# One attention kernel, and where TensorE's program holds the products of probabilities with values

## The edit

Only the steps of six entries of TensorE's list change. Group 0's four parts stand together in step 13 (33), group 1's in step 4 (44); before, they stood in steps 9, 9, 12, 13 and 18, 19, 2, 4. The other engines' lists stay as they are.

```diff
 PE_JOBS = [(-20, "x", 0), (-17, "qk", 0), (-17, "qk", 1), (-15, "qk", 2), (-10, "qk", 3), (11, "max", 0),
-           (13, "v", 0), (16, "v", 1), (21, "max", 1), (29, "mix", 0), (29, "mix", 1), (32, "mix", 2),
-           (33, "mix", 3), (38, "mix", 4), (39, "mix", 5), (42, "mix", 6), (44, "mix", 7), (47, "y", 0),
+           (13, "v", 0), (16, "v", 1), (21, "max", 1), (33, "mix", 0), (33, "mix", 1), (33, "mix", 2),
+           (33, "mix", 3), (44, "mix", 4), (44, "mix", 5), (44, "mix", 6), (44, "mix", 7), (47, "y", 0),
            (54, "ft", 0), (57, "fo", 0)]
```

## What the kernel has to compute

```python
y = tanh(concat(emb1[x // 128], emb2[x % 128]) @ W.T + b)
# attention on layernorm(h)
q, k, v = heads(x @ Wq), heads(x @ Wk), heads(x @ Wv)       # 8 heads of 32
wei = einsum('bhtd,bhsd->bhts', q, k) / sqrt(32) + slope[h] * (s - t)
wei = softmax(where(s <= t, wei, -inf))
out = einsum('bhts,bhsd->bhtd', wei, v).reshape(B, T, 256) @ Wo + bo
h = h + out
h = h + layernorm(h) @ weight.T + bias
```

## Where the time went without the edit

| what | value |
|---|---|
| time, median of 3 | 1032.0 us (1031.73 to 1033.17) |
| span of the profiled execution | 1029.3 us |
| TensorE (PE) busy | 903.5 us, 88% |
| VectorE (DVE) busy | 765.0 us, 74% |
| ScalarE (ACT) busy | 699.9 us, 68% |
| GpSimd (POOL) busy | 692.7 us, 67% |
| PE's share of the chain that ended last | 71%; issue 10%, DVE 8%, ACT 5% |
| `o_bank` products, L936 | 15% of the chain, 197.7 us busy in 2048 instructions |

### Profiler output for the unedited kernel

How to read it: one execution, slowest core, us unless ns; L and a number is a source line. 1 busy time by engine, 2 the same in 40 slices (tenths; PEclk the granted TensorE clock), 3 DMA queues, 4 the chain that set the end, 5 groups by cost and what they waited for, 6 DMA issues and landing times.

```text
span 1029.3 us, 27039 instructions
## 1 busy us (share of the span) xinstructions
PE 903.5 (88%) x7495; PEld 637.8 (62%) x7495; DVE 765.0 (74%) x3072; ACT 699.9 (68%) x1540; POOL 692.7 (67%) x839
## 2 busy tenths in 40 slices
PE   2768999989989898998989898998989899899985
PEld 2656666656656565666657566665656566566653
DVE  3448888868778686877868687886868778688762
ACT  3335787867857576875758677675868767577673
POOL 7003888876858587785868678585868858588850
PEclk8867999999989898998989899898989989899997
DMA  5636555555535454552545455354545535455400
GB/s 189 214 83 144 135 125 124 126 119 119 123 79 129 92 124 111 128 124 69 129 102 124 100 129 128 74 124 103 124 95 129 129 77 123 109 124 115 99 8 11
DMA packets 84776, 116.18 MB, mean 113 GB/s; under 512 B 30852, under 2 KB 34500, under 8 KB 83908
## 3 DMA queue, kind: packets, MB, share of 16 engines
q1 hardware_dynamic: 84680, 115.25, 47.6%
HBM read 9.09 MB, written 4.26 MB: 13 GB/s over the span
## 4 chain that ended last, share of the span: by engine, by line
PE 71%; issue 10%; DVE 8%; ACT 5%; SPq 2%; DMA 2%; DVEq 1%; ACTq 0%; POOL 0%; POOLq 0%
PE m_bank L901 18%; PE o_bank L936 15%; PE s_bank L919 14%; PE l_bank L949 6%; PE b_bank L1002 5%; DVE unused L724 3%; PE a_bank L981 3%; PE b_bank L1021 3%; ACT log_sum L576 2%; ACT probs L536 2%; PE a_bank L970 2%; PE a_bank L971 2%; DVE nm_parts L738 2%; SPq L404 1%; PE b_bank L1012 1%
## 5 line engine op out<-in xcount | busy, mean ns | idle before, releaser
L724 DVE CUSTOM_DVE_ANT_0 unused<-m_bank,causal 128x512 bf16<-128x512 f32 (+3 forms) x1024 | 457.2, 484 | 127.6 <-PE m_bank L901 105.7
L536 ACT ACTIVATE probs<-s_bank 128x512 f32<-128x512 f32 x640 | 370.4, 597 | 101.6 <-PE s_bank L919 98.4
L462 POOL TENSOR_SCALAR_AFFINE_SELECT probs<-probs 128x640 f32<-128x640 f32 (+2 forms) x384 | 173.0, 482 | 281.2 <-ACT probs L536 280.9
L901 PE MATMUL m_bank<-stack 98*128 98x512 f32 (+3 forms) x1024 | 313.8, 369 | 26.7 <-DVE row_max L724 18.1
L919 PE MATMUL s_bank<-stack 100*128 100x512 f32 (+3 forms) x1024 | 279.1, 335 | 20.4 <-ACT probs L536 20.3
L901 PEld LDWEIGHTS m_bank<-stack 98*128 98x128 f32 x1024 | 181.8, 198 | 172.8 <-DVE row_max L724 76.8
L343 POOL TENSOR_TENSOR tail<-probs 128x768 f32<-128x768 f32 x124 | 227.1, 1832 | 10.3
L919 PEld LDWEIGHTS s_bank<-stack 100*128 100x128 f32 x1024 | 189.6, 197 | 45.4 <-issue 18.2
L936 PE MATMUL o_bank<-probs,values 128*32 128x512 f32 (+3 forms) x2048 | 197.7, 460 | 2.1 <-DVE mixed L767 2.1
L346 POOL TENSOR_TENSOR tail<-tail,probs 128x512 f32<-128x512 f32 x124 | 159.0, 1282 | 9.7
L349 POOL TENSOR_TENSOR tail<-tail,probs 128x256 f32<-128x256 f32 x124 | 90.7, 731 | 9.7
(11 more groups left out here) (104 smaller groups left out, 1146.6 us busy)
## 6 DMA issues: line engine op xcount, KB each, us to landing
stack<-nat SPq DMA_DIRECT2D x768, 128.0 KB, 2.3
stack<-codes_scratch SPq DMA_DIRECT2D x3, 2048.0 KB, 9.7
out_dram<-out_sb SPq DMA_DIRECT2D x32, 128.0 KB, 2.2
probs<-codes_scratch SPq DMA_DIRECT2D x4, 256.0 KB, 6.7
probs<-codes_scratch SPq DMA_DIRECT2D x1, 1024.0 KB, 11.8
stack<-nm_rows SPq DMA_DIRECT2D x64, 16.0 KB
probs<-in_L_attn_Wq_dram SPq DMA_DIRECT2D x2, 64.0 KB, 4.4
probs<-in_L_attn_Wk_dram SPq DMA_DIRECT2D x2, 64.0 KB, 3.7
```

What stands on the lines that cost most here:

```text
L462: ins = pool.affine_select(out=part, in_=part, compare_op=ALU.is_ge, fill=0.0, base=0, pattern=[[0, width], [1, P]], channel_multiplier=-1)
L536: act.activation(probs[:, g, half, k, :], s_bank[idx % 2][:], ACT.Exp).then_inc(exp_done, 1)
L724: ins = dve.tensor_tensor_reduce(out=unused[:, r % 2, col:col + extent * P], in0=src[:, col:col + extent * P], in1=causal[:, SEQ - extent ...
L901: ins = pe.matmul(dst[:, col:col + extent * P], st[0:ALIBI_ROWS, 0, head, diag:diag + P], st[0:ALIBI_ROWS, 1, head, 0:extent * P], start=T ...
```

## On the chip

The kernel now needs 9.9% more time.

The changed kernel takes 1137.97 us (median of 4, 1128.89 to 1151.92), the kernel before 1031.88 us: slower by a factor of 1.0989 (95% interval 1.092 to 1.1058). The factor leaves out the slowest execution, 1151.92 us, over 1.5% above the fastest; it is also the profiled one (span 1149.1 us), so sums read from the trace lie about 1% above the median.

The account below looks back on a forecast made before the run. TensorE was taken to bound the kernel, only just ahead of VectorE. First group's net 0.7 us and second's 0 to 0.5, less merged places' saving, left about 0.4 us a row, times 32: +13 us, 1045 us, range 1015 to 1070.

Parts of the forecast that it names:

- steps 9 to 12 shorten by about 0.7 us: First group's early places: losing 2.5 us of TensorE's work saves only about 0.7 us, since VectorE has little idle time.
- net 0.7 us a row: First group: VectorE idles about 2 us at the 3.5 us block, where it waited 0.62 us; net loss 0.7 us.
- The second group: Block at step 4: costs as much as VectorE's 1.17 us wait returned from earlier places, or 0 to 0.5 us more.
- What the merged places save: Five returns to the score products disappear per row, 0.14 us each, 0.7 us a row at most.
- The strongest way to the other side: VectorE keeps up from slack elsewhere, returns saved count fully: 32 x 0.7 = 22 us, ending at 1010 us; 0.25 for faster.

## Afterwards

### Why the prediction was wrong

It forecast a slower kernel, 1045 us in a range up to 1070 us; measured were 1138 us. The direction was right, and VectorE does wait behind the block, as it said. What TensorE would do at the places that the products left, the size of the block's cost, the saving from merged places and the clock were not.

- The main cause of the measured outcome: the products left places where TensorE could do nothing else, since VectorE sets the pace there, and came to a place where both engines' next work stands behind them. Behind the output projection VectorE must add the residual and take statistics before it frees the score bank of step 8, and TensorE stands 0.89 us where it multiplied before. In the kernel's page TensorE's wait for VectorE ahead of these products grew from 18.1 to 83.6 us. With group 0's products moved alone the kernel took 1108.8 us; with only their first part (1.1 us of work) back in step 9 it took 1060.5 us. With all parts one step apart, late but never in a block, it still took 1091.7 us: over half of the loss comes from leaving the early places, the rest from standing in one block. And a redundant copy of the first part in step 9, 0.9 us more work, left the stretch from the output projection to the second transposes at the 12.0 us that it took without the copy.
- The main step that failed is the one for the first group: "steps 9 to 12 shorten by about 0.7 us" and "net 0.7 us a row". From the output projection to step 13's products the kernel before took 8.79 us; the changed one took 8.28 us in 5 of the 22 rows and 8.86 us or more in the others, so 2.5 us less work brought 0.5 us or nothing. From there to the second transposes it took 3.73 us instead of 1.58 us, 2.15 us more: the parts cost nearly their full length again. The forecast had 1.4 us for this, from a wait of VectorE of about 2 us where it had been 0.62 us; measured were 2.50 us. So the whole stretch took 1.6 or 2.2 us more in rows without a fall of the clock, 1.98 us on average, where 0.7 us was forecast. What was wrong in it is that a tenth of idle time, an average over 8.5 us, was taken as time that could be won. Of VectorE's 0.88 us there, 0.62 us lay behind the last products, and hardly any near step 9.
- The second group, "0 to 0.5 us": with group 1 moved alone a row of the loop took 0.52 us more, and the kernel 1054.7 us. The size was right, at its upper end, but partly by a wait that the forecast did not have: 0.87 us came back between the linear layer and the next transposes, and the stretch with the block took 1.7 us more in one row and 1.0 in the next. VectorE's wait of 1.17 us at the early place was gone, as forecast, and in one row behind the block it waited 2.68 us where it had waited 0.50 us. Why so little came back: 2.0 us of products were gone, but the transposes now waited for ScalarE's layer norm, 0.93 us in a row of the changed kernel.
- "What the merged places save", 0.7 us a row at most, of which the sum used about 0.5: not found. Over step 7 to 14 TensorE was busy 10.37 us with three places and 10.60 us with one, both at a clock of 1.00, and 10.43 us with two (three parts in step 9, 1046.4 us in all). The term came from a misread row: 0.51 us is a product of 512 columns, and the 0.37 us beside it a mean over 512, 384, 256 and 128 columns. Those of 512 columns alone took 0.50 us on average in the kernel before, in all their places:

```profile
L901 PE MATMUL m_bank<-stack 98*128 98x512 f32 x256 | 128.5, 502 | 24.3 <-DVE row_max L724 15.8 <-DMA stack<-stack 7.2
```

- TensorE's clock was no term of the sum. In the kernel before it was granted 1.00 throughout that stretch. In the changed kernel it fell to 0.50 there in 10 of 22 rows, after waits of about 0.88, 0.49 and 0.58 us at steps 10, 12 and 13, and in one of them the block took 4.71 instead of 3.16 us. Seven rows had the same three waits and no fall; five had only the first two, and there it never fell. Those with a fall took 14.2 us against 12.36 us for the others, 0.85 us a row on average, some 27 us over 32 rows (an estimate from these means). With the first part back in step 9 the waits were 0.27 and 0.57 us and no row fell; with the redundant copy there, 0.48 and 0.59 us, 4 rows fell; with the parts one step apart one row fell that had only the wait at step 10. So the falls go with such short waits; which row falls stays open. The Trainium skill, page "TensorE: Matmul & The Clock Gate", section "A second HAM failure mode: psum-queue depth-cycling", describes something like it for another kernel, in bf16: frequent short idle times between groups of matmuls, as PSUM banks are cycled, make the clock go back and forth between its two levels. The trace agrees with that: in none of the 22 rows was an idle time in this stretch over 0.9 us, and the clock fell in ten.

Together, per row of the loop: 1.98 us (the first group's stretch), 0.85 (the clock), 1.42 (the stretch with the second block), less 0.14 and 0.76 (the two between them) make 3.35 us, where 0.4 was forecast. How the remaining loss divides among the rows outside these 22 was not taken apart. The strongest way to the other side was that VectorE catches up elsewhere and the returns to the scores count in full; neither happened.

### What to carry to other kernels

Before work is moved on the busiest engine, look at what that engine would do at the old place without it: if the next instruction waits for another engine's chain, the work stands there for free, and moving it can cost nearly its full length again at the new place (here 2.15 of 2.5 us). Engine totals and averages over a stretch do not show this; the moment at which the bank two steps back is freed does. And short waits newly opened on TensorE can have a second price, the clock of what follows them (here 0.85 us a row).

### What the runs showed of the hardware

A VectorE instruction over four columns took 0.16 us in one row and 0.72 us in another, and pushed its successors back. In the changed kernel's trace the stretch from the output projection to the second transposes took 12.01 us in the row that starts at 620.21, and 12.61 us in the one at 590.75, with the same work on TensorE. Both rows on VectorE's timeline:

```profile
596.89 0.72 DVE L804 SCALAR_TENSOR_TENSOR shift<-mv,rstd 128x4 f32<-128x4 f32 x1
...
626.32 0.16 DVE L804 SCALAR_TENSOR_TENSOR shift<-mv,rstd 128x4 f32<-128x4 f32 x1
```

GpSimd's selects of the slower of the two rows, by their line (duration in ns, least, median and greatest; first and last start):

```profile
L445 POOL TENSOR_SCALAR_AFFINE_SELECT probs<-probs x3: 293/409/750, 596.8 to 597.9; 128x640 f32<-128x640 f32 x1, 128x256 f32<-128x256 f32 x1, 128x128 f32<-128x128 f32 x1
```

The first of the three started at 596.85, 0.04 us before VectorE's instruction, and with its 750 ns ended at 597.60; VectorE's ended at 597.61. In the kernel before, a like instruction took 0.63 us (513.81) beside a GpSimd sum from 513.68 to 514.41. In the faster row GpSimd's select began only 0.01 us ahead, VectorE's took 0.16 us, and the select took 0.784 us instead of 0.750.

The eight traces together show which is held. In 147 places this VectorE instruction took 0.61 to 0.75 us; each time a GpSimd select or sum had started 0.011 to 0.145 us before it and ended 0.01 to 0.02 us before its end. In 46 places a select began at most 0.010 us ahead of it or 0.014 us behind it: VectorE's took 0.16 us, and the select 0.76 to 0.79 us, where 876 selects of that size elsewhere took 0.749 us (median). So a GpSimd instruction that is ahead by more than 0.01 us holds VectorE's to its own end; where both start together, VectorE's goes first and the select ends 0.01 to 0.04 us later. Two kinds of places differ: in 29, a sum had only 0.03 to 0.07 us left and VectorE's took 0.16 us, and in two, ahead of the first row, it took 0.16 us although a GpSimd instruction over four partitions had begun 0.11 us before. The Trainium skill, page "SBUF — State Buffer", section "SBUF: two separate sides", says that VectorE and GpSimd share one pair of ports as an exclusive lock, given for a whole instruction to the one that starts first while the other blocks, where VectorE's instruction has two inputs in SBUF, as this one has. The traces agree with that but for the two places ahead of the first row, which stay open.

The delay matters here because it opens TensorE's third wait, of about 0.58 us. In the changed kernel, the one with group 0 alone moved, the one with the redundant copy and the one with the first part back, 62 of the 88 rows had the long instruction, and these same 62 had that wait. All 21 falls of the clock in this stretch in these four traces lay among them.
